# Experts' down products as two rounded products instead of one plain 32-bit product

**Profiler page.** The page is one execution under the profiler, slowest core; times in us unless marked ns, Lnnn a source line. Parts: engine busy times, 40 slices in busy tenths (PEclk is TensorE's granted clock), DMA queues, the critical chain, the costliest instruction groups (busy, mean ns, idle before and its releaser), DMA issues. The chain is left out here.

```text
span 2051.2 us, 46507 instructions
## 1 busy us (share of the span) xinstructions
PE 1906.4 (93%) x13428; PEld 1634.0 (80%) x13428; DVE 1363.9 (66%) x3748; ACT 1070.8 (52%) x2588; POOL 712.3 (35%) x587
## 2 busy tenths in 40 slices
PE   3899999999999999999976889899999999999996
PEld 2688788888888887888865777788988888898886
DVE  2578878878788788788855777555555555555531
ACT  2687887877878878878751222223222222232221
POOL 0022222222222122222220000456667666667763
PEclk9999999999999999999998999999999999999998
DMA  5556666666666666666655333344445555444451
GB/s 157 162 160 182 183 169 179 181 170 181 177 172 192 166 179 184 169 178 181 173 141 144 97 99 105 90 80 80 81 83 94 87 100 104 83 79 82 84 96 19
DMA packets 318048, 272.95 MB, mean 133 GB/s; under 512 B 80732, under 2 KB 305326, under 8 KB 317998
## 3 DMA queue, kind: packets, MB, share of 16 engines
q1 hardware_dynamic: 238878, 235.53, 42.7%
q0 software_dynamic: 70656, 30.65, 10.3%
q10 hardware_dynamic: 8464, 6.15, 1.0%
HBM read 151.25 MB, written 120.54 MB: 133 GB/s over the span
## 5 line engine op out<-in xcount | busy, mean ns | idle before, releaser
L1212 POOL DMA_INDIRECT out<-ff_y,ff_idxs x128 | 261.7, 2045 | 233.5 <-DVE ff_y L1494 177.9
L1267 ACT ACTIVATE ff_sg<-ffp_g 128x500 f32<-128x500 f32 x192 | 113.0, 589 | 365.4 <-PE ffp_g L1604 365.4
L1199 POOL DMA_INDIRECT ff_xg<-xs_d,ff_idxg x128 | 214.4, 1675 | 245.4 <-issue 232.4
L524 ACT ACTIVATE sb_prob<-sb_ssb,sb_mx 125x250 f32<-125x250 f32 x512 | 253.1, 498 | 61.6 <-DVE sb_rinv L614 33.8
L1479 DVE TENSOR_TENSOR ff_wide<-ff_sg,ffp_u 128x500 f32<-128x500 f32 x192 | 129.3, 673 | 199.9 <-PE ffp_u L1604 199.9
L1618 PE MATMUL ffp_d<-ff_wd,ff_wide 128*125 128x192 f32 x1536 | 259.9, 326 | 1.2 <-issue 0.8
L1604 PE MATMUL ffp_g<-ff_xsp,ff_wsp 128*128 128x500 f32 x960 | 251.1, 392 | 1.6 <-DVE ff_xsp L1355 1.6
L1604 PE MATMUL ffp_u<-ff_xsp,ff_wsp 128*128 128x500 f32 x960 | 249.5, 390 | 0.0
L1618 PEld LDWEIGHTS ffp_d<-ff_wd,ff_wide 128*125 128x125 f32 x1536 | 247.8, 188 | 1.8 <-issue 1.2
L822 PE MATMUL ps_qps<-sb_hsp,sb_wsp 128*128 128x250 f32 x1280 | 184.9, 291 | 31.9 <-DVE sb_hsp L728 22.9
L1604 PEld LDWEIGHTS ffp_u<-ff_xsp,ff_wsp 128*128 128x128 f32 x960 | 181.2, 189 | 37.2
(11 more groups left out here) (190 smaller groups left out, 3550.7 us busy)
## 6 DMA issues: line engine op xcount, KB each, us to landing
bias_d<-sb_rsb SPq DMA_DIRECT2D x256, 219.6 KB
sb_bsk<-bias_d SPq DMA_DIRECT2D x256, 218.8 KB
hx_d<-sb_hx SPq DMA_DIRECT2D x32, 336.0 KB
sb_hxl<-hx_d SPq DMA_DIRECT2D x32, 336.0 KB
ff_wd<-WdT SPq DMA_DIRECT2D x16, 576.0 KB, 6.3
xs_d<-sb_xs SPq DMA_DIRECT2D x32, 238.0 KB
bias_d<-sb_rsb SPq DMA_DIRECT2D x256, 25.5 KB
sb_bsk<-bias_d SPq DMA_DIRECT2D x256, 25.4 KB
```

What stands on the lines that cost most here:

```text
L524: a.activation(prob[:, s % 2, t], ssb[:, s % 2, t], ACT.Exp, bias=mx[:, s % 2, t:t + 1], scale=-1.0, accum_out=rs[:, t, s:s + 1]).then_inc ...
L1199: g.indirect_dma_start(xg[:, t], None, xs_d[:, :], bass.IndirectOffsetOnAxis(idxg[:, t:t + 1], 0), bounds_check=last).then_inc(gat[t // HT ...
L1212: g.indirect_dma_start(out_d[:, :], bass.IndirectOffsetOnAxis(idxs[:, t:t + 1], 0), y[:, t], None, bounds_check=last, compute_op=ALU.add). ...
```

**Timings so far.**

| what | value |
|---|---|
| time, median of 3 runs (lowest to highest) | 2059.84 us (2055.66 to 2062.31) |
| the profiled execution: its own time, its span | 2052.84 us, 2051.2 us |
| TensorE matmul busy | 1906.4 us (93%) |
| TensorE weight load busy | 1634.0 us (80%) |
| VectorE busy | 1363.9 us (66%) |
| ScalarE busy | 1070.8 us (52%) |
| GpSimd busy | 712.3 us (35%) |
| granted TensorE clock, mean | 0.986 of full speed |

**Computes.**

```python
scores = jax.nn.sigmoid(x @ gate_weight.T)
capacity = math.ceil(n / E * TOP_K)                      # 1000
topk_score, topk_ids = jax.lax.top_k(scores.T, capacity)
xg = x[topk_ids]
gate = jax.nn.silu(jnp.einsum('ecd,efd->ecf', xg, Wg))   # 768 hidden values
up = jnp.einsum('ecd,efd->ecf', xg, Wu)
out = jnp.einsum('ecf,edf->ecd', gate * up, Wd)          # the down products
out = out * topk_score[..., None]
y = jnp.zeros((n, d), x.dtype).at[topk_ids.reshape(-1)].add(out.reshape(-1, d))
```

**Change tried.** The hidden values are no longer kept as plain 32-bit numbers. ScalarE copies each unit to a rounded high part (`h_top`), VectorE subtracts to get the rounded low part, and the down weights are split in the same way into `wdsp`, high and low side by side. Per tile and block, one product takes the high values with both weight parts (384 columns), and a second one adds the low values with the high weights (192 columns) to the right half of the accumulator. ScalarE and VectorE then scale and add the two halves into `y`, a tile at a time instead of a pair. The split of the next gate and up weights on ScalarE goes one piece to a tile. The low parts and the split weights lie in rooms of the shared expert that are free by then.

```diff
-        hT = wide[:, 0:ME * CAPACITY].rearrange("p (m n) -> p m n", m=ME)
+        h_top = sb("h_top", [128, ME, CAPACITY], F32R)
+        h_rest = sb("h_rest", [128, ME - FIRST, CAPACITY], F32R)
+        h_first = sh.x_room[:].rearrange("p (m n) -> p m n", m=FIRST)
+        hraw = sh.xraw[:, :, 0]
+        wdsp = sh.w_room[:].rearrange("p (m a n) -> p m a n", m=ME, a=2)
...
-        DN = CAP_T // 2
+        DN = CAP_T
...
             def load_d(e):
-                wait(sp, d_mm, DN * e)
+                wait(sp, wd_lo, e)
...
+            def hidden_high(e, n):
+                act.wait_ge(h_ev, UNITS * e + n + 1)
+                wait(act, d_mm, DN * e)
+                m, half = n % ME, n // ME
+                a.activation(h_top[:, m, half * HALF:(half + 1) * HALF], hraw[:, n % 2], ACT.Copy).then_inc(h_hi, 1)
...
                     a.activation(sg[:, n % 2], gps[n % 2][:], ACT.Silu).then_inc(g_ev, 1)
-                if more:
-                    for j in range(TR):
-                        rows_high(e + 1, j)
-                        if j == 0:
-                            weights_high(e + 1)
+                    if n > 0:
+                        hidden_high(e, n - 1)
+                    if n == 2:
+                        act.wait_ge(wd_ld, 16 * (e + 1))
+                        wait(act, d_mm, DN * e)
+                        a.activation(wdsp[:, :, 0], wd[:], ACT.Copy).then_inc(wd_hi, 1)
+                hidden_high(e, UNITS - 1)
+                for t in range(CAP_T):
+                    if more and t % 2 == 0:
+                        rows_high(e + 1, t // 2)
+                    act.wait_ge(d_mm, DN * e + t + 1)
...
+                    a.activation(y[:, t], dps[t % 2][:, 0], ACT.Copy, scale=gsc[:, t:t + 1]).then_inc(ya_ev, 1)
+                    if more and t < TR:
+                        weights_piece(e + 1, t)
...
+            def hidden_low(e, n):
+                dve.wait_ge(h_hi, UNITS * e + n + 1)
...
+                v.tensor_tensor(h_low(m, own), hraw[:, n % 2], h_top[:, m, own].bitcast(F32), ALU.subtract).then_inc(h_lo, 1)
...
-                    v.tensor_tensor(hT[:, m, half * HALF:(half + 1) * HALF], sg[:, n % 2], ups[n % 2][:], ALU.mult).then_inc(h_ev, 1)
+                    if n > 1:
+                        dve.wait_ge(h_lo, UNITS * e + n - 1)
+                    v.tensor_tensor(hraw[:, n % 2], sg[:, n % 2], ups[n % 2][:], ALU.mult).then_inc(h_ev, 1)
+                    if n > 0:
+                        hidden_low(e, n - 1)
+                    if n == 3:
+                        dve.wait_ge(wd_hi, e + 1)
+                        v.tensor_tensor(wdsp[:, :, 1], wd[:], wdsp[:, :, 0].bitcast(F32), ALU.subtract).then_inc(wd_lo, 1)
...
-                    for i in range(2):
-                        t = 2 * j + i
-                        ins = v.tensor_scalar(y[:, t], dps[j % 2][:, i], gsc[:, t:t + 1], None, ALU.mult)
-                    ins.then_inc(y_ev, 1)
+                    dve.wait_ge(ya_ev, DN * e + t + 1)
+                    v.scalar_tensor_tensor(out=y[:, t], in0=dps[t % 2][:, 1], scalar=gsc[:, t:t + 1], in1=y[:, t], op0=ALU.mult, op1=ALU.add).then_inc(y_ev, 1)
+                    if more and t < TR:
+                        weights_low(e + 1, t)
...
-                        for m in range(ME):
-                            ins = m_(dps[j % 2][:, i], hT[:, m, t * TP:(t + 1) * TP], wd[:, m], start=m == 0, stop=m == ME - 1)
+                    for m in range(ME):
+                        last = m == ME - 1
+                        if last:
+                            m_(ps[:, 1], h_low(m, own), wdsp[:, m, 0], start=False, stop=False)
+                        ins = m_(both, h_top[:, m, own], wdsp[:, m].rearrange("p a n -> p (a n)"), start=m == 0, stop=last)
+                        if not last:
+                            m_(ps[:, 1], h_low(m, own), wdsp[:, m, 0], start=False, stop=False)
                     ins.then_inc(d_mm, 1)
```

More of the change, by code:

```diff
@@ L969, in __init__ @@
         self.wraw = sb("s_wraw", [128, 2, 2, F_SH])
-        self.wsp = sb("s_wsp", [128, 2, 3, F_SH], F32R)
+        self.w_room = sb("s_w_room", [128, 2 * 3 * F_SH], F32R)
+        self.wsp = self.w_room[:].rearrange("p (i k n) -> p i k n", i=2, k=3)
         self.wd = sb("s_wd", [128, MS, D])
         self.xraw = sb("s_xraw", [128, 2, 2, CHUNK])
-        self.xsp = sb("s_xsp", [128, 2, 2, 2, CHUNK], F32R)
+        self.x_room = sb("s_x_room", [128, 8 * CHUNK], F32R)
+        self.xsp = self.x_room[:].rearrange("p (a h k n) -> p a h k n", a=2, h=2, k=2)
         self.ld = sem("s_ld")
@@ L1007, in feed_forward, with h_low @@
         s_hT = sb("s_hT", [128, MS, CHUNK])
-        wide = sb("wide", [128, ME * CAPACITY + 32])
+        wide = sb("wide", [128, 5 * SPAN + BLOCKS * 128])
         sc, hit, eq, run, zero = (wide[:, i * SPAN:(i + 1) * SPAN] for i in range(5))
         posi = wide[0:TP, 5 * SPAN:5 * SPAN + BLOCKS * 128].rearrange("p (b n) -> p b n", b=BLOCKS).bitcast(I32)
-        hT = wide[:, 0:ME * CAPACITY].rearrange("p (m n) -> p m n", m=ME)
+        FIRST = 8 * CHUNK // CAPACITY
+        assert FIRST * CAPACITY == 8 * CHUNK and 2 * 3 * F_SH == ME * 2 * D and HALF == CHUNK
+        h_top = sb("h_top", [128, ME, CAPACITY], F32R)
[3 more added lines that the diff above has]
+        wdsp = sh.w_room[:].rearrange("p (m a n) -> p m a n", m=ME, a=2)
+        def h_low(m, own):
+            return h_first[:, m, own] if m < FIRST else h_rest[:, m - FIRST, own]
         thr = sb("thr", [128, 1], I32)
@@ L1085, in feed_forward @@
         h_ev = sem("h_ev")
+        h_hi = sem("h_hi")
+        h_lo = sem("h_lo")
+        wd_hi = sem("wd_hi")
+        wd_lo = sem("wd_lo")
+        ya_ev = sem("ya_ev")
         d_mm = sem("e_d_mm")
@@ L1209, in body @@
                 for t in range(CAP_T):
-                    apart(pool, (c_ld, 80), *[(is_ld, 16 * (e + 1)), (sca, 16 * CAP_T * e)] * (t == 0), *[(y_ev, DN * e + t // 2 + 1)] * (t % 2 == 0))
+                    apart(pool, (c_ld, 80), *[(is_ld, 16 * (e + 1)), (sca, 16 * CAP_T * e)] * (t == 0), (y_ev, DN * e + t + 1))
                     g.indirect_dma_start(out_d[:, :], bass.IndirectOffsetOnAxis(idxs[:, t:t + 1], 0), y[:, t], None,
@@ L1261, in _, with weights_piece @@
                 rows_high(0, j)
+            def hidden_high(e, n):
[3 more added lines that the diff above has]
+                a.activation(h_top[:, m, half * HALF:(half + 1) * HALF], hraw[:, n % 2], ACT.Copy).then_inc(h_hi, 1)
+            def weights_piece(e, j):
+                i, k = j // 2, j % 2
+                if j == 0:
+                    act.wait_ge(wgu_ld, 96 * (e + 1))
+                    wait(act, gu_mm, 2 * UNITS * e)
+                a.activation(wsp[:, i, 2 * k], wraw[:, i, k], ACT.Copy).then_inc(w_hi, 1)
             def body(e, more, lists):
@@ L1267, in body @@
                     a.activation(sg[:, n % 2], gps[n % 2][:], ACT.Silu).then_inc(g_ev, 1)
-                if more:
-                    for j in range(TR):
-                        rows_high(e + 1, j)
-                        if j == 0:
-                            weights_high(e + 1)
+                    if n > 0:
[9 more added lines that the diff above has]
+                    act.wait_ge(d_mm, DN * e + t + 1)
+                    if t == 0:
+                        act.wait_ge(sc_ev, e + 1)
+                        wait(act, sca, 16 * CAP_T * e)
+                    a.activation(y[:, t], dps[t % 2][:, 0], ACT.Copy, scale=gsc[:, t:t + 1]).then_inc(ya_ev, 1)
+                    if more and t < TR:
+                        weights_piece(e + 1, t)
             turns(act, body)
@@ L1471, in _ @@
                 dve.wait_ge(y_st[i], 32 * (CHUNKS // 2))
+            def hidden_low(e, n):
+                dve.wait_ge(h_hi, UNITS * e + n + 1)
+                m, half = n % ME, n // ME
+                own = slice(half * HALF, (half + 1) * HALF)
+                v.tensor_tensor(h_low(m, own), hraw[:, n % 2], h_top[:, m, own].bitcast(F32), ALU.subtract).then_inc(h_lo, 1)
             def body(e, more, lists):
@@ L1476, in body @@
                     dve.wait_ge(g_ev, UNITS * e + n + 1)
-                    wait(dve, d_mm, DN * e)
-                    m, half = n % ME, n // ME
-                    v.tensor_tensor(hT[:, m, half * HALF:(half + 1) * HALF], sg[:, n % 2], ups[n % 2][:], ALU.mult).then_inc(h_ev, 1)
+                    if n > 1:
[6 more added lines that the diff above has]
+                        v.tensor_tensor(wdsp[:, :, 1], wd[:], wdsp[:, :, 0].bitcast(F32), ALU.subtract).then_inc(wd_lo, 1)
                     if lists and 0 < n <= 2 * HOT and n % 2 == 0:
                         one_hots(e + 2, n // 2 - 1)
[L1482 to L1486, removed]
-                        list_out(e + 2)
[L1488 to L1491, removed]
-                    for i in range(2):
-                        t = 2 * j + i
-                        ins = v.tensor_scalar(y[:, t], dps[j % 2][:, i], gsc[:, t:t + 1], None, ALU.mult)
```

(24 more changed lines are left out.)

**Predicted.** The prediction took TensorE to bound the experts' stage: 2060 us, less 38 us for cheaper down products, plus 10 us of stalls from VectorE's lag, gives 2032 us, range 2010 to 2053 us.

**Effect.** The edit saved 1.2% of the run time.

The changed kernel takes 2031.55 us (median of 4 runs, 2028.71 to 2037.18) against 2058.79 us before (median of 4, 2055.66 to 2062.31): a ratio of 0.9876, 95% interval 0.9858 to 0.9895, 22 to 29 us less. The forecast was 2032 us.

The account below looks back on a forecast made before the run.

Parts of the forecast that it names:

- TensorE sets the pace, and what goes to ScalarE and VectorE runs beside it.: Experts' stage: TensorE busy nine tenths and more of every slice; added work goes to idling ScalarE and to VectorE.
- The pair costs 290 ns, 180 for the 384 columns and 110 for the 192.: Down products: two rounded products replace each plain one, priced by columns at 290 ns against 339 ns.
- the 344 ns that the prediction feared: Down products, slower case: pairs keep the tower's pace, 4 us lost; with 1 us stalls per expert 2078 us; slower 0.09.
- the tower's 132 ns less some 20 ns that the tower was said to add: Narrow down product: tower's 192-column products took 132 ns, column reckoning gave 100 ns; 110 ns was taken.
- The plain product costs 339 ns, so 49 ns are saved 768 times, 38 us.: Down products before the change: two records of 170 ns each; replacing all 768 by pairs saves 38 us.
- VectorE's lag stalls TensorE by 0.7 us at unit 7 in each of 14 turns.: Units 2 to 5 ask 11.3 us of VectorE against 9.1 us of TensorE; stalls by unit 7 total 10 us.
- The down phase has room on both engines.: Experts' down phase: ScalarE and VectorE have room for the added work; no stall was counted there.

**Why the prediction was right.**

The cause of the gain is the price of the product on TensorE, the engine that sets the pace of the experts: 326 ns for a plain 32-bit product of 192 columns, 285 ns for the two rounded ones that replace it. With the whole change in place but plain products put back (the low parts made and not used), the kernel took 2054.03 us, 0.9989 of the time before (0.9979 to 1.0); with the pair it takes 0.9876 of it.

What was forecast, step by step:

- *TensorE sets the pace, and what goes to ScalarE and VectorE runs beside it.* Right. VectorE's busy time in a turn rose from 25.90 us of 45.39 to 34.09 us of 44.06, ScalarE's from 12.34 to 23.23, and the turn became 1.33 us shorter.
- *The pair costs 290 ns, 180 for the 384 columns and 110 for the 192.* Right for the pair: 285 ns, and not the 344 ns that the prediction feared. With the second product doubled to 384 columns a pair takes 350 ns, 175 ns a product; that leaves 110 ns for the narrow one, if the wide one costs the same beside it. The narrow product had been priced at the tower's 132 ns less some 20 ns that the tower was said to add. That reason was wrong, and that the term held is partly luck, as the rows under this list show.
- *The plain product costs 339 ns, so 49 ns are saved 768 times, 38 us.* This term was mis-sized. 170 ns a record came from dividing the group's 4.07 us by its 24 records, but the group ends with the last record's whole 326 ns. From start to start a record is 163 ns and a product 326; 41 ns times 768 are 31 us.
- *VectorE's lag stalls TensorE by 0.7 us at unit 7 in each of 14 turns.* The place was right and the size too large: the unit's up products started late in 14 turns, and one interval between gate groups is 2.45 us instead of 2.27 (1416.99 to 1419.44), about 0.2 us. The size came from adding up durations, 11.3 us for VectorE's work in units 2 to 5. VectorE's instructions took what was forecast (subtraction of a unit 0.67 us for 0.64 forecast, of the weights 1.35 for 1.4), but one starts some 0.08 us before the record of the one ahead ends (1417.49 and 0.67 make 1418.16; the next starts at 1418.08), and a sum of durations counts that each time. The one-hot pass of unit 6 also took 0.78 us, against 1.01 before the change.
- *The down phase has room on both engines.* On average it has, but the step failed in the order of the work: VectorE writes out the next list, about 1.2 us, ahead of the eviction of tile 4, and tile 6 waits for that accumulator, in 14 turns; the last two tiles take 4.31 us with this wait and 3.84 us without it, 0.47 us. Before the change the list stood in the first pair of tiles, and the six products of a tile took 1.95 us; now they take 1.71 us.

The tower's products of 192 columns, and the group that follows them (trace of before, timeline of TensorE):

```profile
327.86 1.32 PE L884 MATMUL ps_qps<-sb_wsp,sb_hsp 128*125 128x192 f32 x10
329.01 0.38 PE L891 MATMUL ps_cps<-sb_ident,sb_xs 125*16 125x125 f32 x2
```

The ten records last 1.32 us, 132 ns each, but the next product starts after 1.15 us, so one costs 115 ns. Some 17 of the 20 ns are therefore the end of the group's last record, the same error that made the plain product 339 ns. For the narrow product it was taken off under another name; for the plain one it stayed.

So the sum held with two terms off: 7 us too much for the products, and 10 us of stalls forecast at one place where two places cost 8 to 9 us. By the corrected terms it is 31 us less and 8 to 9 more, 22 to 23 us less, at the near end of the measured 22 to 29. The traces agree: from the first gate product of the first expert to the start of the last up product the stage took 708.9 us before and 687.5 after, 21.4 us less with 15 of the 16 down phases in it. The forecast had 28 us less; that it met the measured median to 0.5 us is luck. With both waits removed by moving the list output and the weight subtraction, a turn fell from 44.06 to 43.38 us and the kernel took 2024.61 us, 0.9844 of the time before.

On the price of the products the Trainium skill has two rules. Its page "FP8 and Floating Point Precision", section "TensorE Precision Notes", counts four passes for a true 32-bit product; 192 columns four times at 2.4 GHz are an estimated 320 ns by that page, and the trace's 326 ns agree. Its page "TensorE: Matmul & The Clock Gate", section "LDWEIGHTS (loading the stationary operand)", gives a load's time as its columns divided by 1.2, an estimated 104 ns for 125 columns. The tower's 115 ns for 192 columns, with a load for each product, and the 110 ns left in the pair fit a floor near it, where the columns themselves take 80 ns at 2.4 GHz and 384 columns cost only 15 ns above theirs. Within the pair, however, a wide product starts 0.09 us after the narrow one, and that the load is what holds the narrow product was not tried alone.

**What to carry to other kernels.**

Price a product from start to start, never by a group's busy time over its count, and take narrow products from a row of their own width: here a product of 384 columns cost 175 ns in a row of its like and one of 192 columns 115, so one wide product costs less than two narrow ones. When the engine that sets the pace gets faster, look for the accumulator that another engine frees after an unrelated task; here moving two such tasks was worth another 0.3%. Splitting a plain 32-bit product into rounded parts paid here because the splitting fitted on engines with idle time; where it did not fit for a moment TensorE waited, and an average share does not show that.

**What the runs showed of the hardware.**

GpSimd's gathers became slower though nothing about them was changed: 1675 ns in the mean before, 1971 ns after. The timeline of the changed kernel shows with what they coincide:

```profile
1408.02 1.33 POOL L1217 DMA_INDIRECT ff_xg<-xs_d,ff_idxg  x1 [0.30 <-issue]
...
1409.47 2.28 DVE L1371 TENSOR_TENSOR ff_one_hi<-ff_hi_all,ff_iota 125x2048 bf16<-125x2048 f32 x1
1409.66 3.29 POOL L1217 DMA_INDIRECT ff_xg<-xs_d,ff_idxg  x1 [0.31 <-issue]
...
1412.85 1.35 DVE L1533 TENSOR_TENSOR sh_s_w_room<-ff_wd,sh_s_w_room 128x1152 fp32r<-128x1152 f32 x1
...
1413.26 2.10 POOL L1217 DMA_INDIRECT ff_xg<-xs_d,ff_idxg  x1 [0.30 <-issue]
```

A gather that starts during one of VectorE's passes over two operands in SBUF ends about 1.2 us after that pass ends (1412.95 after 1411.75, 1415.36 after 1414.20), as if it began only then; one that starts clear of them takes 1.3 us. In this trace all 59 gathers that start under such a pass end 1.16 to 1.20 us behind it. The weight subtraction is one more pass in the way, and 14 of the 59 start under it; the others are mostly under the one-hot passes. With that subtraction and the list output moved later, the mean was 1668 ns again. The longer gathers cost nothing here, since GpSimd still waits 6.86 us for the first scaled tile of that turn (9.54 us before), but it takes from that slack. The Trainium skill's page "SBUF — State Buffer", section "Who interferes with whom", says that such a VectorE instruction contends with a GpSimd instruction that reads SBUF. These rows agree, for a gather that reads its indices there.
